# Carrying the running state by a VectorE addition in place of a product with the identity

### What does this kernel compute?

```python
e = v[:, :, 1:, :] - y_ar[:, :, :-1, :]
qa = -jax.nn.leaky_relu(-q2 * scale, negative_slope=0.02)
ka = jax.nn.sigmoid(k2 * scale * 0.02)
ma = jnp.einsum('bhqd,bhkd->bhqk', qa, ka)
ma = jnp.where(jnp.tril(jnp.ones((t - 1, t - 1), dtype=bool)), ma, 0.0)
y_ma = jnp.einsum('bhqk,bhkd->bhqd', ma, e)
...
out = merge(y_ar) @ w_proj.T + b_proj + (merge(y_ma) @ w_proj.T + b_proj)
```

### Which lines change?

The product with the identity is left out, so the PSUM bank holds the new part alone. In a batch's first tile VectorE's masked product goes straight to the state, as before. In the others it goes to a new tile, `step`; VectorE waits for it and adds the old state to it in a second operation, whose end is what TensorE waits for.

```diff
+        step = sb("step", [P, KC, HH, HD])
...
-                nc.vector.tensor_tensor(state[(n + 1) % 2][:].rearrange("p f h c -> p (f h) c"),
-                                        state_b[:, 0:C].rearrange("p (h c) -> p h c", c=HD),
-                                        heads[:].rearrange("p f h -> p (f h)").unsqueeze(2).broadcast_to([P, H, HD]),
-                                        ALU.mult).then_inc(state_ready, 1)
+                own = state[(n + 1) % 2] if FIRST_OF_B[n] else step
+                last = nc.vector.tensor_tensor(own[:].rearrange("p f h c -> p (f h) c"),
+                                               state_b[:, 0:C].rearrange("p (h c) -> p h c", c=HD),
+                                               heads[:].rearrange("p f h -> p (f h)").unsqueeze(2).broadcast_to([P, H, HD]),
+                                               ALU.mult)
+                if FIRST_OF_B[n]:
+                    last.then_inc(state_ready, 1)
+                else:
+                    last.then_inc(step_ready, 1)
+                    dve.wait_ge(step_ready, states(n) - n // S.TB)
+                    nc.vector.tensor_tensor(state[(n + 1) % 2][:].rearrange("p f h c -> p (f h c)"),
+                                            step[:].rearrange("p f h c -> p (f h c)"),
+                                            state[n % 2][:].rearrange("p f h c -> p (f h c)"), ALU.add).then_inc(state_ready, 1)
...
-                    if not FIRST_OF_B[n]:
-                        nc.tensor.matmul(state_b[:, f * P:(f + 1) * P], keep["ident"][:], state[n % 2][:, f], start=True, stop=False)
                     last = nc.tensor.matmul(state_b[:, f * P:(f + 1) * P], k_in[n % RING][:, f * P:(f + 1) * P], rows,
-                                            start=FIRST_OF_B[n], stop=True)
+                                            start=True, stop=True)
```

More of the change, by code:

```diff
@@ L2147, in stage_final @@
         out_full, yT_ready, proj_full, o_ready = sem("out_full"), sem("yT_ready"), sem("proj_full"), sem("o_ready")
-        sum_ready, rest_ready = sem("sum_ready"), sem("rest_ready")
+        sum_ready, rest_ready, step_ready = sem("sum_ready"), sem("rest_ready"), sem("step_ready")
         def states(n):
```

### What does the profiler show before the change?

One profiled execution on the slowest core, in us unless ns is written; L12 is line 12 of the kernel. 1 busy time (PEld: TensorE's weight loads), 2 busy tenths in 40 slices (PEclk: granted clock), 3 DMA queues, 4 the chain that ended last, 5 costly groups with the idle time before them and its releaser, 6 DMA issues. The chain is left out here.

```text
span 2901.5 us, 50430 instructions
## 1 busy us (share of the span) xinstructions
PE 2575.3 (89%) x16540; PEld 1275.2 (44%) x16658; DVE 2289.4 (79%) x5728; ACT 1583.7 (55%) x3345; POOL 677.8 (23%) x861
## 2 busy tenths in 40 slices
PE   3648999999999999977685699999999999998799
PEld 2422454444444444421453234444454454442387
DVE  4868888888888887857576798888888888885476
ACT  1424666676666666666333246556666666665311
POOL 3247110101010101067212450010101011005653
PEclk8869999999999999988898699999999999998899
DMA  7574354434343334223796733030335253424764
GB/s 253 198 232 149 125 171 152 150 103 143 105 123 99 116 99 127 71 84 102 222 300 196 202 118 77 19 77 27 79 98 136 82 152 92 116 68 140 204 188 130
DMA packets 408908, 386.30 MB, mean 133 GB/s; under 512 B 108753, under 2 KB 362354, under 8 KB 407634
## 3 DMA queue, kind: packets, MB, share of 16 engines
q1 hardware_dynamic: 395490, 347.62, 40.0%
q0 software_dynamic: 13168, 35.55, 4.2%
HBM read 245.93 MB, written 137.12 MB: 132 GB/s over the span
## 5 line engine op out<-in xcount | busy, mean ns | idle before, releaser
L1365 ACT ACTIVATE layer_probs<-layer_score 128x512 f32<-128x512 f32 (+3 forms) x2560 | 1260.6, 534 | 810.6 <-PE layer_score L1591 660.8
L1444 DVE TENSOR_REDUCE layer_peaks<-layer_max 128x1 f32<-128x512 f32 x1536 | 974.6, 682 | 121.2 <-PE layer_max L1624 109.7
L1591 PE MATMUL layer_score<-layer_QT,layer_KZ 98*128 98x512 bf16 (+7 forms) x2489 | 801.0, 354 | 59.2 <-ACT layer_probs L1365 43.6
L1624 PE MATMUL layer_max<-layer_KZ,layer_QT 128*128 128x512 bf16 (+5 forms) x2513 | 756.1, 353 | 62.0 <-DMA layer_KZ<-kp 21.8
L1608 PE MATMUL layer_sums<-layer_probs,layer_V 128*32 128x512 f32 (+3 forms) x5120 | 581.3, 550 | 27.3 <-POOL layer_probs L1319 26.0
L1447 DVE CUSTOM_DVE_ANT_0 layer_max<-layer_max,layer_reach 128x128 f32<-128x128 f32 (+3 forms) x1024 | 482.6, 511 | 107.9 <-PE layer_max L1624 100.5
L1591 PEld LDWEIGHTS layer_score<-layer_QT,layer_KZ 128*128 128x128 bf16 (+1 forms) x2560 | 229.6, 98 | 530.2 <-ACT layer_probs L1365 357.0
L1319 POOL TENSOR_SCALAR_AFFINE_SELECT layer_probs<-layer_probs 128x512 f32<-128x512 f32 x256 | 164.1, 642 | 1154.1 <-ACT layer_probs L1365 1153.9
L1624 PEld LDWEIGHTS layer_max<-layer_KZ,layer_QT 128*128 128x128 bf16 (+1 forms) x2560 | 242.3, 98 | 411.8 <-DVE layer_peaks L1444 102.1
L1608 PEld LDWEIGHTS layer_sums<-layer_probs,layer_V 128*32 128x32 f32 x5120 | 120.3, 110 | 265.5 <-issue 197.2
L1324 POOL TENSOR_TENSOR layer_hrstd<-layer_hve,layer_half 128x1 f32<-128x1 f32 x67 | 36.3, 541 | 537.1 <-DVE layer_hve L1497 537.0
(11 more groups left out here) (285 smaller groups left out, 2787.9 us busy)
## 6 DMA issues: line engine op xcount, KB each, us to landing
layer_w<-in_L_ffn_w SPq DMA_DIRECT2D x134, 512.0 KB, 4.3
xs<-zeros SPq DMA_DIRECT2D x36, 256.0 KB, 3.8
layer_QT<-qp SPq DMA_DIRECT2D x48, 192.0 KB, 5.3
layer_KZ<-kp SPq DMA_DIRECT2D x48, 192.0 KB, 5.5
layer_eg<-in_L_ffn_experts_gate SPq DMA_DIRECT2D x72, 128.0 KB, 2.2
layer_eu<-in_L_ffn_experts_up SPq DMA_DIRECT2D x72, 128.0 KB, 2.3
layer_ed<-in_L_ffn_experts_down SPq DMA_DIRECT2D x72, 128.0 KB, 2.2
layer_slot_x<-xs SPq DMA_DIRECT2D x18, 512.0 KB, 4.7
```

The source lines that it names most:

```text
L1365: nc.scalar.activation(probs[:, m // 4 % QUADS, j, q0:TOK], score_b[m % SCORE_BANKS][:, q0:TOK], ACT.Exp)\
L1444: nc.vector.tensor_reduce(peaks[:, 4 * t + j, ch:ch + 1], max_b[k % MAX_BANKS][:], AX_X, ALU.max)\
L1591: nc.tensor.matmul(dst[:, q0:TOK], keys, queries, start=True, stop=True).then_inc(score_full, 1)
L1624: nc.tensor.matmul(dst[:, 0:w], queries, keys, start=True, stop=True).then_inc(peak_full, 1)
```

### How long did it take before?

| What | us |
|---|---|
| Median of 3 runs (2903.57 to 2905.73) | 2903.59 |
| Profiled execution | 2903.23 |
| Its span | 2901.5 |
| TensorE busy in the span | 2575.3 |
| VectorE busy in the span | 2289.4 |
| TensorE busy from 2745 to 2818 us, of 73.00 us (granted clock 1.00) | 72.88 |
| VectorE busy in the same stretch | 49.68 |

### Did it help?

The kernel needs nearly the same time, 0.41% less.

The changed kernel takes 2891.82 us (median of 7 runs, 2885.81 to 2901.23), the kernel before 2903.59 us (7 runs, 2902.71 to 2906.55): a ratio of 0.9959, 95% interval 0.9947 to 0.9972. That is 11.8 us faster by the medians; the interval stands for 8 to 15 us.

The account below looks back on a forecast made before the run. The prediction took TensorE's instruction stream to bound the last stage; 28 tiles x 0.445 us saved is 12.5 us, with VectorE's additions hidden: 2903.6 - 12.5 = 2891.1 us, 8 chances in 10 between 2889.0 and 2895.0 us.

Parts of the forecast that it names:

- the term: TensorE's stream in the last stage loses four identity loads, 0.445 us, in each of 28 tiles: 12.5 us shorter.
- addition and wait: VectorE's new 128x256 addition and the wait before it, in 28 tiles: 0.5 us each, within 1.56 us of idle time.
- 0.6 us of idle time a tile: VectorE's idle time left before its masking products: 1.56 - 0.445 - 0.5 us, so VectorE doesn't become the limit.
- ScalarE's copy of the values' output: Projection's input: needs 1.50 us after the values, loads come at 1.56; no new wait, or under 0.1 us a tile.
- The way to a slower kernel: VectorE holds up the masking if addition and wait pass 1.56 us; at 2 us each, 12 us added, 2916 us; chance 0.03.

### Why was the prediction right?

- **The main cause.** The kernel is faster because TensorE, which bounds the last stage, has four loads and products with the identity fewer in 28 of its 32 tiles. The stage, from its first product to the end of the span, went from 168.61 to 156.14 us, 12.47 us less, and the pitch (from the values of one tile to those of the next) from 5.10 to 4.66 us. The change forecast was 28 x 0.445 = 12.5 us and 2891.1 us for the kernel; it took 2891.82 us, within the range of 2889.0 to 2895.0. The stage shows that the term was sized rightly; that the whole kernel came within 0.7 us is in part luck, as its runs spread from 2885.81 to 2901.23 us. With these products put back into columns that nobody reads, and the state still carried by VectorE, the kernel took 2903.77 us, as before the change: it is the room in TensorE's order that counts, and not the way that the state takes.
- **VectorE's addition is hidden.** The prediction put addition and wait at 0.5 us against 1.56 us of idle time a tile. The addition measured 0.432 us, and in the steady tile shown under the last point 0.45 us pass from the product's start to the addition's. With the addition left out the kernel took 2892.0 us, the same as with it, and with two additions in its place 2888.9 us with a stage of the same length (156.40 us). The addition only turns waiting for TensorE into work.
- **How much room is left.** The prediction expected 0.6 us of idle time a tile to remain; in a steady tile it is 0.78 us (25.6 us over all 32 tiles). This size was off: the addition with its wait was taken at 0.5 us instead of 0.45, and the idle time before at the mean of all tiles, 1.56 us, where a steady tile had 1.64. The forecast of the time doesn't hang on it.
- **The projection finds its input in time.** The prediction named ScalarE's copy of the values' output as the next thing that could hold TensorE up, with the projection's loads 1.56 us after the start of the values. They came at 2772.71 - 2771.15 = 1.56 us; the copy had ended at 2772.60 us, 0.11 us ahead, in the timeline after:

```profile
2772.23 0.37 ACT L2293 COPY final_yT<-final_out_b 128x256 f32<-128x256 f32 x1 [3.95 <-PE final_out_b L2364]
```

  In the stretch from 2745 to 2882 us the projection waits for this copy once, for 0.4 us, in the tile that has no growth, as it did before the change. A further cut between values and projection would meet this wait first.
- **The way to a slower kernel.** The prediction expected a slower kernel once addition and wait pass 1.56 us of idle time, and counted VectorE's operations at the lengths that they have in the kernel before. That count comes near only while GpSimd is out of the way. With four additions in a row (4 x 0.45 = 1.8 us) and GpSimd's work left out, the kernel took 2903.61 us, the time of the kernel before (that count would give 28 x 0.24 = 7 us more), with VectorE waiting for no other engine in a steady tile and a pitch of 5.17 us. With GpSimd at work it took 2932.17 us, as the errors and the last addition were shifted under GpSimd's queries and the addition behind them, and grew. In the changed kernel itself the addition just misses GpSimd's work, in a steady tile of its timeline:

```profile
2773.28 0.73 POOL L2211 TENSOR_TENSOR final_x_in<-final_x_in,final_bias 128x256 f32<-128x256 f32 x1
...
2773.56 0.42 DVE L2248 TENSOR_TENSOR final_step<-final_state_b,final_heads 128x256 f32<-128x256 f32 x1
...
2774.01 0.42 DVE L2257 TENSOR_TENSOR final_state<-final_step,final_state 128x256 f32<-128x256 f32 x1
```

  GpSimd's last addition ends at 2773.28 + 0.73 = 2774.01 us, as VectorE's begins. The forecast needed no term for GpSimd. A second addition used 0.45 us of the 0.78 us of idle time at no cost; whether the rest can be used as freely was not run.

### What carries over to other kernels?

Where one engine is busy without a gap and the chain of waits never leaves it, work moved from it to an engine that waits for it in every tile is worth the room that it takes in the bound engine's order (here 0.445 / 4 = 0.11 us for a load and its product, not the 0.28 us that the profile gives as one product's length), times the tiles. Count the receiving engine's idle time before you move more, and look at what else runs when its later operations are shifted: a VectorE operation with two inputs in SBUF that slides under GpSimd's work can cost more than the operation that was added (here the two errors grew by 0.95 us, where one addition takes 0.45 us). When the effect is as small as the spread of whole runs, measure the stage from its own first instruction.

### What did the runs show of the hardware that was not expected?

- VectorE's operations with both inputs in SBUF grew when they began while GpSimd's tensor operations ran: with four additions in a row in each tile two errors took 1.43 us and the last addition 0.72, against 0.48 and 0.42 us with GpSimd's work left out. GpSimd's two queries took 1.52 us there and 1.19 us in the changed kernel. The last addition of zeros, which was under way when GpSimd's queries began, did not grow (1.34 us for the three with GpSimd at work and with it quiet). The changed kernel has one such place too: in the last tile of the first batch, which has no growth, the two errors take 0.80 us, begun at 2810.84 us while GpSimd's addition runs from 2810.56 to 2811.29 us; the kernel before shows the same 0.80 us there. VectorE's final sum, which has one input in PSUM, didn't grow: it took 0.41 us with GpSimd's addition beside it. The Trainium skill, page "SBUF — State Buffer", section "Who interferes with whom", states that a VectorE instruction with two SBUF inputs contends with a GpSimd instruction that reads SBUF, and one with at most one such input, outside the two-port modes, doesn't. The trace agrees with this rule.
- TensorE kept the granted clock of 1.00, its higher level (2.4 GHz), from 2750 to 2880 us also in the kernel with four additions in a row in each tile, where it was busy for 104.78 of 130 us and waited some 1.2 us in a tile:

```profile
2750.00:2880.00 130.00, 104.78 (x1422) 83.60 (x1426) 125.80 (x206) 14.95 (x42) 61.87 (x85) 1.00 0.54 154
```

  The columns are the stretch, its length, the busy time of TensorE, its loads, VectorE, ScalarE and GpSimd, then the granted clock, the share of the DMA engines and GB/s. So no part of that kernel's loss in this stretch is the clock's.
